# The shared expert's first product moved behind the fourth expert group, its weights loaded in the ring's order, and six weight blocks cast ahead where eight were

## What was changed

The 16 tiles of the shared expert's first product, and their GELUs, come after the second product of the fourth group (`SHG = 3`) and use banks 3 to 5 in turn. Their weights are two half blocks in the ring's stream. Slot E takes the first expert's weights; the second half of slot D serves once as a slot of the ring. Blocks of groups 12 and 13 are no longer cast ahead.

```diff
--- before.py
+++ after.py
@@ -55,8 +55,8 @@
 
-CAST = [EX0 + 2 * g + 1 for g in range(12, 20)]
-CAST_PARTS = [CAST[0:3], CAST[3:4], CAST[4:7], CAST[7:8]]
+CAST = [EX0 + 2 * g + 1 for g in range(14, 20)]
+CAST_PARTS = [CAST[0:3], CAST[3:4], CAST[4:5], CAST[5:6]]
 
@@ -78,6 +78,9 @@
 G2_END = np.cumsum(NT2).tolist()
 
+SHG = 3
+
+
 def turned_after(gi):
 
     return 2 if HE[GROUPS[gi][0]] == 1024 else 1
@@ -98,6 +101,7 @@
 
     stream = [(EX0 + 2 * g + k, h) for g in range(NG) for k in range(2)
               for h in range(2)]
+    stream[4 * SHG + 4:4 * SHG + 4] = [(SW1, 0), (SW1, 1)]
     stream += [(SW2, 0), (SW2, 1)]
     stream += [(UP0 + k // 2, k % 2) for k in range(4)]
     loads, at, queue, gelu = [], {}, [], {}
@@ -107,13 +111,12 @@
         at[key] = place
         loads.append(("half", key, place, free))
 
-    for place, free in ((("C1", 0), ("w", 32)), (("C1", 1), ("w", 32)),
-                        (("M", 0), ("s2", 30)), (("X", 0), ("s2", 30)),
-                        (("B0", 0), ("dn", 8)),
-                        (("B0", 1), ("dn", 8)), (("D", 0), ("dn", 12)),
-                        (("B1", 0), ("dn", 16)), (("B1", 1), ("dn", 16)),
-                        (("E", 0), ("sh", 12)), (("E", 1), ("sh", 16)),
-                        (("S", 1), ("sh", 16))):
+    for place, free in ((("E", 0), ("w", 24)), (("E", 1), ("w", 24)),
+                        (("X", 0), ("w", 24)), (("C1", 0), ("w", 32)),
+                        (("C1", 1), ("w", 32)), (("M", 0), ("s2", 30)),
+                        (("B0", 0), ("dn", 8)), (("B0", 1), ("dn", 8)),
+                        (("D", 0), ("dn", 12)), (("D", 1), ("slot", 2)),
+                        (("B1", 0), ("dn", 16)), (("B1", 1), ("dn", 16))):
         into(place, free)
     nco = 0
     nrows = 4
@@ -134,7 +137,7 @@
         elif place == ("D", 0) and nco == 0:
             loads.append(("core", 0, 0, free))
             loads.append(("core", 1, 1, free))
-        elif place[0] != "M" and len(at) < len(stream):
+        elif place not in (("M", 0), ("D", 1)) and len(at) < len(stream):
             into(place, free)
 
     def take(where, n):
@@ -160,7 +163,7 @@
             take((gi, 1, hc), 1)
         if more and turned_after(gi) == 1:
             turned += more
-            rows(turned, 3 if HE[ORDER[ORDER.index(e) + 1]] == 1024 else 0)
+            rows(turned)
         cores(CORE.get(gi, (0, 0))[0])
         n = len(tiles(e))
         for lh in range(2):
@@ -170,8 +173,12 @@
                  ("g2", G2_END[gi] - NT2[gi] + (lh + 1) * n))
         if more and turned_after(gi) == 2:
             turned += more
-            rows(turned)
+            rows(turned, 3)
         cores(CORE.get(gi, (0, 0))[1])
+        if gi == SHG:
+            used((SW1, 0), ("sh", 16))
+            used((SW1, 1), ("sh", 16))
+            into(("S", 1), ("sh", 16))
     assert nco == 32 and len(at) == len(stream) and not queue
     return loads, gelu
 
@@ -365,7 +372,6 @@
         return slot["S"][:, th * 4096 + lc * 512:th * 4096 + (lc + 1) * 512]
 
     GROW_BANK = [6, 7, 6, 7, 3, 4, 6, 7]
-    SH_BANK = [5, 1, 2, 0, 3, 4]
 
     def grow(ti):
         if ti < 4:
@@ -464,7 +470,6 @@
     WQ = [[place_of(k, q) for q in range(4)] for k in QS]
     WO = [[place_of(k, q) for q in range(4)] for k in OS]
     DN = [[place_of(k, q) for q in range(4)] for k in DS]
-    SWA = [place_of("E", q) for q in range(4)]
     RING, GELU = ring_plan()
     HALF, CORE_W = {}, {}
     for kind, what, place, _free in RING:
@@ -538,7 +543,7 @@
     f_c, f_e = s_ka, s_va
 
     FREE = {"w": s_w, "s2": s_s2, "dn": s_dn, "sh": s_sh, "g1": s_g1, "g2": s_g2,
-            "co": s_co, "tx": s_tx}
+            "co": s_co, "tx": s_tx, "slot": s_slot}
     CHUNKS = []
     for e in range(NE):
         for c0 in range(0, 1025 - C[e], 512):
@@ -883,24 +888,11 @@
         down_tile(15)
 
-        for z in range(16):
-            th, hc = z // 8, z % 8
-            if z < 6:
-                e.wait_ge(*((s_lg, 1), (s_g, 14), (s_g, 15), (s_g, 16), (s_gra, 5),
-                            (s_grd, 1))[z])
-            else:
-                e.wait_ge(s_us, z - 5)
-            wait_load(SWA[hc // 2])
-            for lc in range(8):
-                a = (hc // 2) * 2048 + lc * 256 + (hc % 2) * 128
-                t = mm(e, bank[SH_BANK[z % 6]][:], slot["E"][:, a:a + 128], gT(th, lc),
-                       lc == 0, lc == 7)
-            t.then_inc(s_sh, 1)
-            if z < 4:
-                grow_tile(4 + z)
-
-
-        emptied = {3: (s_us, 11), 4: (s_us, 12), 5: (s_us, 13),
+        for ti in range(4, 8):
+            grow_tile(ti)
+
+
+        emptied = {3: (s_gra, 5), 4: (s_grd, 1), 5: (s_lg, 1),
                    6: (s_gra, 6), 7: (s_grd, 2)}
         nx = ntx = nco = nturn = nm = 0
 
@@ -957,7 +949,7 @@
                 w, ld = HALF[EX0 + 2 * gi, hc // 4]
                 z = 8 * gi + hc
                 if z < 3:
-                    e.wait_ge(s_us, (16, 14, 15)[z])
+                    e.wait_ge(s_g, (16, 14, 15)[z])
                 else:
                     e.wait_ge(s_u, z - 2)
                 wait_load(ld[(hc % 4) // 2])
@@ -968,6 +960,20 @@
                     t = mm(e, bank[z % 3][:, 0:C[ex]], w[:, a:a + 128],
                            XgT(lc, C[ex]), lc == 0, lc == 7)
                 t.then_inc(s_g1, 1)
+
+        def shared1():
+            for z in range(16):
+                th, hc = z // 8, z % 8
+                b = 3 + z % 3
+                w, ld = HALF[SW1, hc // 4]
+                e.wait_ge(*emptied[b])
+                wait_load(ld[(hc % 4) // 2])
+                for lc in range(8):
+                    a = ((hc % 4) // 2) * 2048 + lc * 256 + (hc % 2) * 128
+                    t = mm(e, bank[b][:], w[:, a:a + 128], gT(th, lc),
+                           lc == 0, lc == 7)
+                t.then_inc(s_sh, 1)
+                emptied[b] = (s_us, z + 1)
 
         def gemm2(gi):
             nonlocal nm
@@ -1005,6 +1011,8 @@
                 turn(th, q)
             for _ in range(CORE.get(gi, (0, 0))[1]):
                 core_tile()
+            if gi == SHG:
+                shared1()
 
         def last_stage(emptied):
 
@@ -1219,16 +1227,15 @@
         for d in range(12, 16):
             down_gelu(d)
 
-        for z in range(16):
-            th, hc = z // 8, z % 8
-            e.wait_ge(s_sh, z + 1)
-            if z == 0:
-                e.wait_ge(s_dn, 12)
-                e.wait_ge(s_pos, 2)
-            act(e, Us(th, hc), bank[SH_BANK[z % 6]][:], AF.Gelu,
-                bias=b1s[:, NCH_TOT + hc:NCH_TOT + hc + 1]).then_inc(s_us, 1)
-            if z in (0, 2):
-                grow_copy(4 + z)
+        grow_copy(4)
+        grow_copy(6)
+
+        def shared_gelus():
+            for z in range(16):
+                th, hc = z // 8, z % 8
+                e.wait_ge(s_sh, z + 1)
+                act(e, Us(th, hc), bank[3 + z % 3][:], AF.Gelu,
+                    bias=b1s[:, NCH_TOT + hc:NCH_TOT + hc + 1]).then_inc(s_us, 1)
 
         def x2_gelus(where):
@@ -1265,6 +1272,8 @@
                 x2_gelus((gi, 2, i))
             for th, q in TURN.get((gi, 2), []):
                 turn_copies(th, q)
+            if gi == SHG:
+                shared_gelus()
 
         e.wait_ge(s_flag, 1)
         reg = e.value_load(flg[0:1, 0:1])
@@ -1948,12 +1957,11 @@
         block("C1", WO[3], WO0 + 3)
         cast(CAST_PARTS[1])
         cast(CAST_PARTS[2])
+        cast(CAST_PARTS[3][0:1], 0, 2)
         e.wait_ge(s_q, 32)
         block("C0", DN[0], DN0)
         e.wait_ge(s_w, 20)
         block("D", DN[1], DN0 + 1)
-        e.wait_ge(s_w, 24)
-        block("E", SWA, SW1)
 
         def rows_in(i):
             m = ROW_M[i]
@@ -1986,9 +1994,9 @@
                                     wsrc(what[0], 2 * what[1] + q)
                                     ).then_inc(ld[q][0], 16)
 
-        ring(RING[0:4])
-        cast(CAST_PARTS[3])
-        ring(RING[4:9])
+        ring(RING[0:6])
+        cast(CAST_PARTS[3][0:1], 2, 4)
+        ring(RING[6:11])
 
         e.wait_ge(s_flag, 1)
         reg = e.value_load(flg[0:1, 0:1])
@@ -2018,7 +2026,8 @@
         e.wait_ge(s_hd, 144)
         for i in range(4):
             rows_in(i)
-        ring(RING[9:-4])
+        ring(RING[11:12])
+        ring(RING[12:-4])
 
         def gather(signal, dst, src, i):
```

## What the kernel has to compute

```python
x = layernorm(x + attn(x))                 # linear attention, 2048 wide
h = x @ down_w + down_b                    # 2048 -> 1024
probs = softmax(x @ router_w + router_b - 1e-7 * cost); topv, topi = top_k(probs, 2)
gate = softmax(topv)
for k in range(2):                         # 8 experts, hidden 1024, 2048, 3072, 4096, 1024, ...
    out += gate[k] * sum_e(gelu(gelu(h * mask[k, e]) @ w1[e] + b1[e]) @ w2[e] + b2[e])
out += 0.1 * (gelu(gelu(h) @ shared_w1 + shared_b1) @ shared_w2 + shared_b2)
out = out @ up_w + up_b + (gelu(x) @ core_w + core_b)
return layernorm(x + out)
```

## Where the time went without the edit

| | us |
|---|---|
| median of 3 runs | 1107.69 (1104.87 to 1189.35) |
| profiled execution | 1108.88 |
| its span (slowest core, core 0) | 1107.3 |
| spans of the 8 cores | 1086.0 to 1107.3 |
| mean granted TensorE clock | 0.977 to 0.983 |
| PE busy, PE weight load busy | 1006.3 (91%), 586.6 (53%) |
| DVE, ACT, POOL busy | 432.1, 276.6, 241.4 |

### Profiler output for the unedited kernel

The page is one execution under the profiler, slowest core; times in us unless marked ns, Lnnn a source line. Parts: engine busy times, 40 slices in busy tenths (PEclk is TensorE's granted clock), DMA queues, the critical chain, the costliest instruction groups (busy, mean ns, idle before and its releaser), DMA issues.

```text
span 1107.3 us, 19406 instructions; the slowest of 8 cores (1086.0 to 1107.3 us)
## 1 busy us (share of the span) xinstructions
PE 1006.3 (91%) x7072; PEld 586.6 (53%) x7146; DVE 432.1 (39%) x686; ACT 276.6 (25%) x488; POOL 241.4 (22%) x342
## 2 busy tenths in 40 slices
PE   5799999999999999979799879989599999889896
PEld 2344444444444445446577756644467777654452
DVE  0243344656669885205521211221112221111597
ACT  0110033443232353426421101111111112112217
POOL 9110040411002210141222311431222232233200
PEclk9999999999999999989999989999799999999898
DMA  9999999999999999999999999999998999999919
GB/s 147 168 182 170 166 143 113 154 179 193 147 110 116 162 169 142 183 179 177 153 180 168 166 191 168 198 193 168 201 208 199 199 205 222 220 212 258 225 38 294
DMA packets 89560, 195.67 MB, mean 177 GB/s; under 512 B 6625, under 2 KB 6625, under 8 KB 89458
## 3 DMA queue, kind: packets, MB, share of 16 engines
q0 software_dynamic: 78256, 164.09, 92.4%
q1 hardware_dynamic: 11202, 30.22, 8.5%
HBM read 308.64 MB, written 36.64 MB: 312 GB/s over the span
## 4 chain that ended last, share of the span: by engine, by line
PE 68%; DMA 22%; issue 3%; DVE 3%; POOL 2%; ACT 1%; another core or an unknown queue 0%; DVEq 0%; POOLq 0%; ACTq 0%; SPq 0%
PE bk L180 66%; DMA ms<-hd,tok 5%; DMA rD<-wts 5%; DMA rA<-x 3%; DMA rS<-wts 3%; DMA rS<-wb 3%; DMA ms<-yd,slt 2%; PE bk L928 1%; DMA yd<-ms 1%; DMA hd<-rC 1%; DVE ms L188 1%; DVE rA L1624 0%; PE bk L636 0%; ACT rC L184 0%; POOL rD L1923 0%
## 5 line engine op out<-in xcount | busy, mean ns | idle before, releaser
L184 ACT ACTIVATE rC<-bk,sml 128x240 bf16<-128x240 f32 (+5 forms) x160 | 74.7, 468 | 386.8 <-PE bk L180 382.9
L180 PE MATMUL bk<-rD,rB 128*128 128x128 bf16 x2048 | 123.9, 223 | 19.1 <-DMA rD<-wts 14.6
L180 PEld LDWEIGHTS bk<-rD,rB 128*128 128x128 bf16 x2048 | 120.1, 100 | 24.5 <-issue 23.2
L180 PE MATMUL bk<-rC 128*128 128x512 bf16 (+9 forms) x712 | 111.8, 315 | 8.0 <-DMA rC<-wts 3.5
L188 DVE TENSOR_TENSOR rA<-rA,bk 128x512 f32<-128x512 f32 x64 | 43.5, 680 | 179.5 <-PE bk L180 179.4
L180 PEld LDWEIGHTS bk<-rC 128*128 128x128 bf16 (+4 forms) x720 | 68.2, 102 | 48.3 <-issue 14.7
L180 PE MATMUL bk<-rD,rA 128*128 128x512 bf16 x249 | 60.4, 387 | 19.0 <-DMA rA<-x 18.6
L1663 DVE COPY ms<-bk 128x512 f32<-128x512 f32 (+4 forms) x44 | 30.3, 689 | 89.0 <-PE bk L180 89.0
L180 PE MATMUL bk<-rB,rC 128*128 128x512 bf16 (+1 forms) x266 | 60.4, 379 | 3.5 <-ACT rS L184 1.8
L180 PE MATMUL bk<-rE,rC 128*128 128x512 bf16 (+4 forms) x256 | 58.6, 380 | 3.0 <-DVE rA L1624 2.1
L184 ACT ACTIVATE ms<-ms 128x512 f32<-128x512 f32 (+2 forms) x51 | 30.9, 607 | 120.7 <-DVE ms L193 75.9
(11 more groups left out here) (176 smaller groups left out, 1409.6 us busy)
## 6 DMA issues: line engine op xcount, KB each, us to landing
rC<-wts POOLq DMA_DIRECT2D x54, 512.0 KB, 97.5
rE<-wts POOLq DMA_DIRECT2D x50, 512.0 KB, 25.4
wb<-wts POOLq DMA_DIRECT2D x32, 512.0 KB, 76.4
rS<-wts POOLq DMA_DIRECT2D x30, 512.0 KB, 52.7
rD<-wts POOLq DMA_DIRECT2D x28, 512.0 KB, 32.1
rX<-wts POOLq DMA_DIRECT2D x20, 512.0 KB
rA<-x SPq DMA_DIRECT2D x8, 1024.0 KB, 22.3
out<-rA SPq DMA_DIRECT2D x32, 256.0 KB, 3.9
```

The source lines that it names most:

```text
L180: return e.matmul(o, lt, r, start=a, stop=z, skip_group_check=skip)
L184: return e.activation(o, i, f, **kw)
```

## Expected

The prediction took TensorE to bound the kernel up to the router and in the shared expert's first product, transfers from the first expert on. 1107.7 + 19 (later TensorE) - 28 (waits gone) gave about 1099 us, range 1083 to 1117.

## On the chip

The edit cost 3.7% of the run time.

| | before | after |
|---|---|---|
| median, us | 1105.52 (5 runs) | 1148.55 (5 runs) |
| ratio, 95% interval | | 1.0372 (1.0343 to 1.0401) |
| profiled execution, slowest core | 1107.3, core 0 | 1144.9, core 5 |
| mean span of the 8 cores | 1096.1 | 1141.0 |

The change made the kernel 43 us slower. Some executions show the cores of one die at a lower granted clock and run longer; the ratios use the others alone, and on a second chip, where nearly every execution was of this kind, cores 0 to 3, which had the higher clock, are compared as well.

The account below looks back on a forecast made before the run.

Parts of the forecast that it names:

- Where TensorE's work lies: First group starts at about 480 us, not 489; 28 us of product return behind the fourth group; TensorE 19 us later.
- Fewer casts relieve the transfers: Two blocks fewer cast, 12 us each at 170 GB/s; perhaps 6 us come back when those are read as float32.
- TensorE gets 28 us of work in a stretch that starves: Behind the fourth group, TensorE has 28 us of work for one block of weights where transfers are the limit.
- The waits that were to go, 28 us: From the first expert on: of waits of 14.6 and 11.0 us and some 8 us idle time, 28 us go.
- The other side, 1118 us: Rival: queue order and late slots set weight waits, not bytes; 19 us paid, only 9 back; no separate chance given.

## Afterwards

### Why the prediction was wrong

The forecast was 1099 us, a range of 1083 to 1117 and most likely no change; measured were 1148.55 us, 3.7% slower.

*Where TensorE's work lies: near in its sum, wrong in its step.* I had said that the last store of rows and the gather would start about 8 us earlier, the first group so at about 480 us and not at 489, and that 28 us of product would come back behind the fourth group: 19 us in all. The first group started at 477.5 us after a wait of 18.4 us (475.9 and 488.7 us as means of the cores), and the product took 28 us, so TensorE was some 15 us later. But the gather was issued only 0.9 us earlier, as the store took 12.7 us where it had taken 9.0; the group started earlier because the gather landed after 3.7 us in place of 16. With eight blocks cast in the changed kernel the first group started at 485.5 us as a mean. So half or more of the gain came from the casts, which I had not counted here, and it is luck that the start came out near. Nor does any run show that this lateness is paid in full.

*Fewer casts relieve the transfers: wrong, in sign.* I counted two casts, 12 us each, as saved, less 6 us for dearer reads later. In the kernel before, with only the list of casts shortened from eight blocks to six, the time went from 1109.05 to 1117.97 us. Dropping two casts gave back more than I had put, 35 us of transfer time from 280 to 480 us, but it stood idle (share 0.85, not 1.03), because each load there waits for a slot, not for bandwidth. A busy share near 1 was read as "limited by transfers"; it was filler that could wait. The first group did start 7 us earlier, and that was lost again: from 800 to 900 us, where blocks once cast are now read as float32, TensorE was busy for 88 to 92 us where it had been 98.

*TensorE gets 28 us of work in a stretch that starves: wrong, and the main term.* I had taken the product behind the fourth group for work that TensorE does in a stretch in which it would otherwise wait for weights. The product gave TensorE work, but it took away the transfers' slots. The ring, the slots that GpSimd fills with weights in one order, has six there, each of half a block. Two held the product's own weights and one, the second half of S, held its input, all until the product's last tile; the other three were full. So GpSimd issued nothing for 35.4 us, and the share of time in which the DMA engines are busy, from 540 to 600 us on core 0, fell from 1.07 to 0.59. Ahead of the first group the same product had run against transfers issued earlier, at a share of 1.06 (core 0 of before; the share is the number before the last):

```profile
460.00:481.00 21.00, 20.45 (x94) 9.11 (x93) 0.86 (x3) 8.08 (x13) 5.40 (x6) 1.00 1.06 198
```

**The main cause of the slowdown, and the largest part that the runs show, is that the product now stands where no transfer can be issued while it runs**: with the same work on TensorE and the same transfers, and three slots given free ahead of the product, 13 to 15 us came back (1180.25 to 1166.81 us on a second chip, and 1150.9 to 1135.7 on its cores 0 to 3). The move with the new ring order accounts for 30 of the 43 us (1148.55 us against 1117.97 with only the casts changed), and the transfers are idle for 37.5 us from 480 to 620 us as a mean of the cores, where it was 1.2. Behind the first group the product cost 11 us less (1137.13 us), with a pause of 27 us in place of 35.

*The waits that were to go, 28 us: wrong.* The sum took 28 us of TensorE's waits off the time. Only the later wait for rows went (10.2 us in one piece). The waits on core weights in rD rose from 14.6 to 22.2 us, and those for float32 weights in rC and rX, 3.5 us and hardly any before, to 14.4 and 9.4: what the transfers missed in the pause they delivered late, with the share at 1.06 from 600 us on (core 0).

*The other side, 1118 us:* the rival outcome that I had named, that the waits for weights are set by the order of the queue and by slots that come free late, is what happened, but it let 9 us come back all the same and priced the casts at nothing. With 10 us for the casts and 15 for the slots added and nothing coming back, the sum from 1107.7 + 19 is 1152 us, near the measured one. That sum is a check made afterwards, and its terms need not add up so: of the 30 us that the move costs, 13 to 15 are shown to be the three slots. How the other half divides between the idle transfers that are left (20.3 us in the kernel with slots freed) and TensorE's later work stays open. With the product behind the first group and eight blocks cast, the kernel was 22 us slower than before, with 25.6 us more of idle transfers and TensorE's work later too; it doesn't part them either.

The Trainium skill, "DMA: Bandwidth & Descriptors", section "Anatomy of one DMA — SWDGE (gpsimd) path", says that the DMA engines do not wait on semaphores: a wait happens on the issuing sequencer, before dispatch. The trace agrees: one wait of 35.4 us on GpSimd, with the share of the transfers at 0.59 about it (540 to 600 us, core 0), and three half blocks issued within 5 us after it. The Trainium skill, "Perfetto Trace Analysis", section "Optimization Strategy", says that where the most contended engine changes over time, performance may be improved by interleaving the regimes. The kernel before did that with this product (transfer share 1.06 beside it), and the change put it where the transfers could not run beside it (0.59).

### What to carry to other kernels

TensorE work is a good filler in a stretch limited by transfers only if transfers can be issued while it runs: count the free slots at that point, its own operands' included, against its length (here 28 us of work, and of six slots none free, each worth about 6 us of transfers). A busy share of the transfers near 1 doesn't say that bytes are what limits a stretch: look at what the issuing queue waits for, and at whether the bytes are ones that somebody waits for. Price a filler by the transfer time that it takes where it stands, not by its bytes: a cast was put at 12 us and took 17 to 18. When work is moved away from under a latency, what it hid and what it will now block are two separate terms.

### What the runs showed that was not expected

A longer wait of TensorE did not cost it more clock. On core 0 of the kernel before and core 5 of the changed one the granted clock was at its lower level, 1.2 GHz (0.50), when the first group started, after waits of 6.25 and 18.4 us, and the group's first 64 matmuls took 6.97 and 5.97 us. Over all cores there is no such order: they took 6.5 to 7.4 us after waits of 4.0 to 10.9 us in the kernel before, and 6.0 to 7.3 us after waits of 16.0 to 19.9 us in the changed one. Where TensorE had not waited they took 4.66 us. So starting at the lower level cost 1.3 to 2.8 us.

The two casts stood in the way of the rows. The gather of the first rows took 14 to 19 us from issue on seven cores of the kernel before and 3.5 to 4.2 us in the change, where the casts are fewer and less is queued ahead of it. With six blocks cast and the product at its old place, no core waited for rows at all. None of this set the end of the kernel: that kernel's first group started 7 us earlier than before (482.1 and 488.7 us), and it was 9 us slower.
